# Time mix of four sequences in an unrolled, changed order, and channel mix weights split once and kept as halves

**Profiler page.** One profiled execution on the slowest core, in us unless ns is written; L12 is line 12 of the kernel. 1 busy time (PEld: TensorE's weight loads), 2 busy tenths in 40 slices (PEclk: granted clock), 3 DMA queues, 4 the chain that ended last, 5 costly groups with the idle time before them and its releaser, 6 DMA issues.

```text
span 1806.5 us, 27124 instructions
## 1 busy us (share of the span) xinstructions
PE 1670.5 (92%) x9270; PEld 1421.0 (79%) x9270; DVE 1160.2 (64%) x2175; ACT 1031.4 (57%) x1809; POOL 511.3 (28%) x648
## 2 busy tenths in 40 slices
PE   3888999999999999999898999999999999999996
PEld 2666778877777777778776788988989898989895
DVE  5998622257776776687765765666666666666652
ACT  5465553336666666666664444565656556565652
POOL 3444210101222111223122021343434343343432
PEclk9999999999999999999999999999999999999998
DMA  5565548873465444665327336676767676767671
GB/s 190 159 210 200 149 142 248 239 216 88 118 181 131 118 115 120 167 174 119 111 84 186 106 134 210 216 256 226 242 231 246 228 254 225 259 223 252 231 239 24
DMA packets 114615, 328.21 MB, mean 182 GB/s; under 512 B 29663, under 2 KB 29663, under 8 KB 100770
## 3 DMA queue, kind: packets, MB, share of 16 engines
q1 hardware_dynamic: 94242, 287.42, 48.4%
q0 software_dynamic: 15696, 31.21, 9.6%
q10 hardware_dynamic: 4592, 8.52, 1.3%
HBM read 264.31 MB, written 68.94 MB: 184 GB/s over the span
## 4 chain that ended last, share of the span: by engine, by line
PE 61%; DVE 7%; ACT 6%; issue 4%; POOL 1%; DMA 0%; ACTq 0%; DVEq 0%; POOLq 0%
PE bank L53 17%; PE bank L54 17%; PE bank L55 17%; PE bank L2186 2%; PE bank L2172 1%; DVE hd_a L1969 1%; PE bank L2217 1%; PE bank L2214 1%; PE bank L2216 1%; DVE hd_masked L2028 1%; ACT hd_relu L1817 1%; ACT hd_a_hi L1837 1%; PE bank L2725 1%; DVE ex_w_lo L2622 1%; DVE hd_p_lo L2035 1%
## 5 line engine op out<-in xcount | busy, mean ns | idle before, releaser
L2622 DVE TENSOR_TENSOR ex_w_lo<-ex_stage,ex_w_hi 128x1024 fp32r<-128x1024 f32 x207 | 248.5, 1235 | 171.3 <-ACT ex_w_hi L2532 166.6
L1740 POOL TENSOR_SCALAR_AFFINE_SELECT hd_p_full<-hd_p_full 128x128 f32<-128x128 f32 (+1 forms) x192 | 93.1, 494 | 437.3 <-ACT hd_p_full L1867 437.1
L2458 POOL TENSOR_TENSOR ex_a_lo<-ex_a,ex_a_hi 128x256 fp32r<-128x256 f32 x128 | 92.6, 747 | 292.7 <-ACT ex_a_hi L2554 292.6
L53 PE MATMUL bank<-ex_x_hi_a,ex_w_hi 128*128 128x256 f32 x512 | 145.0, 283 | 0.3 <-issue 0.2
L53 PE MATMUL bank<-ex_x_hi_b,ex_w_hi 128*128 128x256 f32 x512 | 144.6, 282 | 0.0
L55 PE MATMUL bank<-ex_x_hi_b,ex_w_lo 128*128 128x256 f32 x512 | 144.1, 282 | 0.0
L55 PE MATMUL bank<-ex_x_hi_a,ex_w_lo 128*128 128x256 f32 x512 | 144.1, 281 | 0.0
L54 PE MATMUL bank<-ex_x_lo_b,ex_w_hi 128*128 128x256 f32 x512 | 144.1, 281 | 0.0
L54 PE MATMUL bank<-ex_x_lo_a,ex_w_hi 128*128 128x256 f32 x512 | 144.0, 281 | 0.0
L2529 ACT ACTIVATE ex_w_hi<-ex_stage 128x1024 fp32r<-128x1024 f32 x134 | 133.8, 1049 | 0.5 <-DMA ex_stage<-in_w_moe 0.5
L53 PE MATMUL bank<-ex_w_hi,ex_a_hi 128*128 128x512 f32 x312 | 126.0, 404 | 0.3 <-DVE ex_w_lo L2622 0.3
(11 more groups left out here) (319 smaller groups left out, 4996.1 us busy)
## 6 DMA issues: line engine op xcount, KB each, us to landing
ex_stage<-in_w_moe SPq DMA_DIRECT2D x69, 1536.0 KB, 6.8
first_w<-in_w_moe SPq DMA_DIRECT2D x23, 1536.0 KB, 6.6
st_qk<-scratch_qk SPq DMA_DIRECT2D x64, 256.0 KB, 3.7
st_raw<-in_w_up SPq DMA_DIRECT2D x64, 256.0 KB, 2.8
st_raw<-in_w_dn SPq DMA_DIRECT2D x64, 256.0 KB, 2.9
st_qk<-scratch_qk SPq DMA_DIRECT2D x128, 64.0 KB, 3.5
scratch_xn<-tm_xn SPq DMA_DIRECT2D x4, 1024.0 KB, 5.6
tm_xn_res<-scratch_xn SPq DMA_DIRECT2D x4, 1024.0 KB, 7.4
```

The source lines that it names most:

```text
L53: pe.matmul(out, lhsT=w_hi, rhs=x_hi, start=first, stop=False)
L1740: pool.affine_select(out=p_full[:, i % 2, at:at + blocks * P], in_=p_full[:, i % 2, at:at + blocks * P], compare_op=ALU.is_ge, fill=0.0, b ...
L2458: pool.tensor_tensor(a_lo[:, chunk.par, m, :], a[:, m, :], a_hi[:, chunk.par, m, :].bitcast(F32), ALU.subtract).then_inc(wide_lo_ready, 1)
L2622: return dve.tensor_tensor(dst, src, hi.bitcast(F32), ALU.subtract)
```

**Starting point.**

| what | value |
|---|---|
| time, median of 3 runs | 1813.09 us |
| profiled execution: its own time, its span | 1808.28 us, 1806.5 us |
| busy: TensorE, VectorE, ScalarE, GpSimd | 92%, 64%, 57%, 28% |
| granted TensorE clock, mean | 0.983 of full speed |
| 45 to 220 us (time mix, projections): TensorE, VectorE busy | 152.06, 146.18 of 175 us |
| 500 to 600 us (heads, channel mix): TensorE, VectorE, ScalarE busy | 92.70, 73.08, 67.44 of 100 us |
| 1100 to 1790 us (experts): TensorE busy | 682.86 of 690 us |
| HBM read and written | 264.31 and 68.94 MB |

**Computes.**

```python
xn = layernorm(x);  out = x + attn_ref(xn) + ffn_ref(xn)

# attn_ref: time mix, then channel mix, for each of B = 4 sequences
x1  = ln(x, ln1_g, ln1_b);  xln = ln(x1, tm_g, tm_b);  xs = shift(xln)
mix = xln * time_first + xs * (1.0 - time_first)
v   = xln @ Wv;  r = sigmoid(mix @ Wr)
vmix = einsum('bth,th->bh', v, dec)[:, None, :]
x2  = x + r * (vmix @ Wo + bo)
xc  = ln(ln(x2, ln2_g, ln2_b), cm_g, cm_b);  xcs = shift(xc)
kc  = square(relu(xcs @ Wck));  vc = kc @ Wcv      # Wck 512x2048, Wcv 2048x512
rc  = sigmoid(xc @ Wcr)
return x2 + rc * vc

# ffn_ref: 16 heads of causal attention (rmsnorm, q, k, v, softmax, Wo, residual),
# then 8 experts of which each token takes 2 (silu(x Wg) * (x Wu)) Wd, and the residual
```

**Modification.** In time mix the loops over sequences are written out and the order of each engine's work is changed: the first sequence normalises the second one's rows ahead of its time sums and residual, the second sequence has an order of its own, TensorE turns the next rows between the matmuls of r and the time row (first sequence) or before the last tile of the gate (the others), the time row of the first sequence goes to another bank, and the wide copy of vmix has its own buffer in place of a part of xcT. ScalarE's, GpSimd's and the DMA queue's lists are reordered to match. In channel mix only the first sequence's slices and the proj slices are split; after the split the halves are stored to two scratch tensors, and the other three sequences load both halves of a slice (512 KB) straight into the buffers that the matmuls read: the next up slice when its buffer's up piece is done, the next four down slices when the last piece of the block before is done.

```diff
@@ -132,6 +131,7 @@
         vecs = sb("vecs", [P, 8, HC])
         one_minus_tf = sb("one_minus_tf", [P, HC])
         vmix = sb("vmix", [P, HC])
+        vmix_wide = sb("vmix_wide", [P, HC, P])
         bo_row = sb("bo_row", [1, H])
         ones_row = sb("ones_row", [1, P])
         steps_left = sb("steps_left", [P, S])
...
+        def row_bank(b):
+            return HC - 1 if b else HC
+
         tokens = "(j p) h -> p j h"
...
                     dve.tensor_tensor_reduce(steps_left[:, :], psum[m][:, :], decay[:, m, :], 1.0, 0.0, ALU.mult,
                                              ALU.add, vmix[:, m:m + 1]).then_inc(vmix_step, 1)
                 dve.wait_ge(vmix_step, b * (HC + 1) + HC)
...
@@ -734,31 +762,54 @@
                     dve.tensor_tensor(k_lo[:, m, :], psum[m][:, :], k_hi[:, m, :].bitcast(F32),
                                       ALU.subtract).then_inc(k_lo_ready, 1)

-            def sequence(b, before, more, more2):
-                if more:
+            def first_sequence():
+                first_scales_x(1)
+                norm_x1(1)
+                time_sums(0)
+                second_scales_x(1)
+                low_w(2)
+                gated(0)
+                residual(0)
+                mixed(1)
+                first_moments_x2(0)
+
+            def second_sequence():
+                time_sums(1)
+                norm_x2(0)
+                second_scales_x2(0)
+                first_moments_x(2, True)
+                gated(1)
+                first_scales_x(2)
+                norm_x1(2)
+                second_scales_x(2)
+                residual(1)
+                first_moments_x2(1)
+                first_moments_x(3, True)
+                mixed(2)
+
+            def sequence(b):
+                if b + 1 < B:
                     first_scales_x(b + 1)
-                if before:
-                    norm_x2(b - 1)
-                time_sums(b, before)
-                if before:
-                    scales(C, b * STATS_C, (b - 1) * 2 + 1)
-                if more:
+                norm_x2(b - 1)
+                time_sums(b)
+                second_scales_x2(b - 1)
+                if b + 1 < B:
                     norm_x1(b + 1)
                 else:
                     mean(0)
+                gated(b)
+                if b + 1 < B:
+                    second_scales_x(b + 1)
                 residual(b)
                 first_moments_x2(b)
-                if more2:
+                if b + 2 < B:
                     first_moments_x(b + 2, True)
-                if more:
+                if b + 1 < B:
                     mixed(b + 1)

             dve.memset(ones_row[:, :], 1.0).then_inc(consts_ready, 1)
             for c in range(HC):
                 dve.memset(xT[:, c, 0:1], 0.0).then_inc(consts_ready, 1)
...
-
-            def sequence(b, before):
-                if before:
-                    v(b)
-                    pe.wait_ge(rc_ready, b * TT)
+            def rc(b, tiles=range(TT)):
+                by_token(2, xc_hi, xc_lo, xc_lo_ready, b * HC, rc_done, tiles)
+
+            def sequence(b):
+                v(b)
+                if b == 0:
+                    pe.wait_ge(w_lo_ready, 2)
                 r(b)
+                if b == 0:
+                    pe.wait_ge(vmix_step, HC)
+                    turn_x(b + 1)
+                    pe.wait_ge(const_in, 16 * N_CONST)
+                    pe.wait_ge(res_loaded, 16)
+                if b > 1:
+                    turn_xc(b - 1)
                 time_row(b)
-                if before:
-                    pe.wait_ge(r_ready, b * TT + TT)
+                if b == 1:
                     turn_xc(b - 1)
-                turn_x(b + 1, True)
-                if before:
-                    rc(b - 1)
+                    pe.wait_ge(w_lo_ready, 3)
+                if b and b + 1 < B:
+                    rc(b - 1, range(TT - 1))
+                    turn_x(b + 1)
+                    rc(b - 1, range(TT - 1, TT))

             def turn_xs(b):
                 pe.wait_ge(xs_ready, b * TT + TT)
                 for c in range(HC):
-                    if b == 0:
-                        if c == HC - 1:
-                            pe.wait_ge(x2_step, (B - 1) * 2 * TT + TT)
+                    if b == 0 and c == row_bank(B - 1):
+                        pe.wait_ge(x2_step, (B - 1) * 2 * TT + TT)
...
+    split_at = {w: n for n, w in enumerate(split)}
+    down_blocks = [o[0:3] for o in order if o[0] != "up" and o[3] == 0]
     proj_at = [order.index(("proj", b, 0, 0)) for b in range(B)]
...
         o_hi = sb("o_hi", [P, O_SLOTS, S], F32R)
         buffers.lend(buffers.OVER_UPS)
-        up_hi = sb("up_hi", [P, DEEP, HC, P], F32R)
-        up_lo = sb("up_lo", [P, DEEP, HC, P], F32R)
+        up = sb("up", [P, DEEP, 2, HC, P], F32R)
+        up_hi, up_lo = up[:, :, 0], up[:, :, 1]
         buffers.lend(buffers.OVER_DOWNS)
-        down_hi = sb("down_hi", [P, DEEP, H], F32R)
-        down_lo = sb("down_lo", [P, DEEP, H], F32R)
+        down = sb("down", [P, DEEP, 2, H], F32R)
+        down_hi, down_lo = down[:, :, 0], down[:, :, 1]
         acc = sb("acc", [P, TT, H])
         gate = sb("gate", [P, 2, H])
...
@@ -1628,11 +1691,47 @@

         @block.sync
         def _(sp):
-            def load_slice(w):
-                kind, b, c, m = slices[w]
+            def load_slice(n):
+                kind, b, c, m = split[n]
                 src = {"up": d["w_up"][c * DEEP + m], "down": d["w_dn"][c * DEEP + m],
                        "proj": d["w_o"][m]}[kind]
-                sp.dma_start(raw[:, w % RAW, :], src).then_inc(raw_in[w % RAW], 16)
+                sp.dma_start(raw[:, n % RAW, :], src).then_inc(raw_in[n % RAW], 16)
+
+            def keep_halves(n):
+                kind, b, c, m = split[n]
+                if kind == "up":
+                    sp.dma_start(d["up_halves"][c * DEEP + m],
+                                 up[:, m].rearrange("p u k n -> p (u k n)").bitcast(F32)).then_inc(up_kept[m], 16)
+                if kind == "down":
+                    sp.dma_start(d["down_halves"][c * DEEP + m],
+                                 down[:, m].rearrange("p u n -> p (u n)").bitcast(F32)).then_inc(down_kept[m], 16)
+
+            def follow_split(n):
+                sp.wait_ge(w_lo_ready, n + 1)
+                keep_halves(n)
+                if n + RAW < len(split):
+                    load_slice(n + RAW)
+
+            def load_next_up(k):
+                kind, b, c, m = order[k]
+                b, c = divmod(b * CHUNKS + c + 1, CHUNKS)
+                if 0 < b < B:
+                    sp.wait_ge(up_done, ups_before[k] + 1)
+                    if b == 1 and c == 0:
+                        sp.wait_ge(up_kept[m], 16 * CHUNKS)
+                    sp.dma_start(up[:, m].rearrange("p u k n -> p (u k n)").bitcast(F32),
+                                 d["up_halves"][c * DEEP + m]).then_inc(up_in[m], 16)
+
+            def load_next_downs(k):
+                at = down_blocks.index(order[k][0:3]) + 1
+                kind, b, c = down_blocks[at] if at < len(down_blocks) else ("none", 0, 0)
+                if kind == "down" and b:
+                    sp.wait_ge(sum_done, sums_before[k] + 1)
+                    for m in range(DEEP):
+                        if b == 1 and c == 0:
+                            sp.wait_ge(down_kept[m], 16 * CHUNKS)
+                        sp.dma_start(down[:, m].rearrange("p u n -> p (u n)").bitcast(F32),
...
-                act.wait_ge(raw_in[w % RAW], w // RAW * 16 + 16)
+            def weight(n):
+                kind, b, c, m = split[n]
+                act.wait_ge(raw_in[n % RAW], n // RAW * 16 + 16)
                 if kind == "up":
-                    n = (b * CHUNKS + c) * DEEP + m - DEEP
-                    if n >= 0:
-                        act.wait_ge(up_done, n + 1)
+                    if c:
+                        act.wait_ge(up_done, c * DEEP + m - DEEP + 1)
+                        act.wait_ge(up_kept[m], 16 * c)
                     dst = up_hi[:, m, :, :].rearrange("p k n -> p (k n)")
                 else:
                     k = order.index((kind, b, c, 0))
                     if sums_before[k]:
                         act.wait_ge(sum_done, sums_before[k])
+                        act.wait_ge(down_kept[m], 16 * (c if kind == "down" else CHUNKS))
                     dst = down_hi[:, m, :]
-                act.activation(dst, raw[:, w % RAW, :], ACT.Copy).then_inc(w_hi_ready, 1)
+                act.activation(dst, raw[:, n % RAW, :], ACT.Copy).then_inc(w_hi_ready, 1)

             def begin(k):
...
@@ -2218,8 +2322,11 @@
                                      stop=(place == 1 and kt == TT - 1))
                 last.then_inc(heads_done, 1)

-            def up(k, b, c, m):
-                pe.wait_ge(w_lo_ready, slice_at["up", b, c, m] + 1)
+            def up_piece(k, b, c, m):
+                if b == 0:
```

(149 more changed lines are left out.)

110 lines of the change are left out of this document (62 added, 48 removed).

**Predicted.** TensorE, busy for 92% of the span, was taken to carry the time. Taking 8 us from time mix and 12 us from the heads with channel mix gave 1813 - 8 - 12 = 1793 us, range 1774 to 1811.

**Effect.** New time over old: 0.9964, so close to no change.

| | kernel before | changed kernel |
|---|---|---|
| median of 20 runs, us | 1813.55 (1807.43 to 1815.78) | 1806.3 (1802.5 to 1813.44) |
| ratio, with its 95% interval | | 0.9964 [0.9954, 0.9974] |
| profiled execution: its own time, its span, us | 1808.28, 1806.5 | 1806.42, 1804.7 |
| VectorE, ScalarE busy, us | 1160.2, 1031.4 | 1106.8, 981.3 |
| HBM read, written, MB | 264.31, 68.94 | 289.47, 85.72 |

The kernel became faster by 0.36%, some 7 us, where 20 us were forecast; 1806.3 us lies inside the range, but the gain is a third of the one that was named.

The account below looks back on a forecast made before the run.

Parts of the forecast that it names:

- 8 us from time mix: Time mix, before about 220 us: reordered work takes back about 8 us of TensorE's waits for normalised rows.
- 12 us from the heads: Heads with channel mix, 400 to 1100 us: 96 fewer splits take 12 us of some 50 us TensorE idle time.
- the traffic of the kept halves: Channel mix: 16.8 MB written and 50 MB loaded where 25 MB were; no time for it in the sum.
- the 20.6 us: Time mix: TensorE's four waits for normalised rows after the first, 47.3 - 26.7 = 20.6 us.
- It mostly fits: Channel mix: four down slices of halves land in about 9 us, while four up pieces take about 19 us.
- What the prediction feared: Channel mix: 12 later blocks each wait 2 us for down halves, freed engines give nothing, 1829 us; slower had chance 0.12.

**Why the prediction was wrong.**

The direction was right and the sum was not: 8 us from time mix and 12 us from the heads were forecast, and the kernel went from 1813.55 to 1806.3 us. Two steps carry the gap of some 13 us: the 8 us of time mix did not come, and the traffic of the kept halves, which the sum put at nothing, costs 4 to 6 us.

**The main cause.** The time mix order gave nothing. With the new time mix alone the kernel took 1814.78 us, ratio 1.0011 [1.0001, 1.0021]. The step that failed is the one by which starting the second sequence's normalisation early takes 8 us out of the 20.6 us that TensorE waits for normalised rows after the first. That start did what it should: in the traces the second time row ends at 90.9 us, where the kernel before has 96.7. Then it is given back. The new list of VectorE puts the third sequence's first moments (the statistics that its normalisation needs; 3.2 us, 91.7 to 94.9) and a gate product (2.5 us) ahead of that sequence's normalisation. In VectorE's timeline of the changed kernel:

```profile
91.73 2.47 DVE L634 BATCH_NORM_STATS2 tm_stats<-tm_x_in 128x6 f32<-128x512 f32 x4
...
94.80 2.47 DVE L721 TENSOR_TENSOR tm_x<-tm_x,bank 128x512 f32<-128x512 f32 x4
```

The normalisation behind them then ran beside GpSimd's work and was slowed by some 3 us more (last section). So TensorE, which by the new order does three tiles of the gate ahead of this turning, waits 4.07 us for the rows, turns them at 114.4 us (at 105.9 us in the kernel before, with no gate tile ahead), and starts the third sequence's matmuls at 121.6 us beside 120.4. Earlier, from 55.7 to 63.2 us, VectorE had waited 7.45 us for the time row with nothing in its list that it could do. With those moments moved into that hole and the product moved behind the normalisation, and nothing else altered, the third sequence's matmuls started at 114.9 us and the kernel took 1799.74 us beside 1807.62 us for the changed kernel on the same chip. So 7.9 us by the medians (6.3 us by the means of six runs each), about the forecast term, were there, and the order of VectorE's list, with what it makes run side by side, is what lost them. The prediction had noted that VectorE is dense in this stage and did not follow its list as far as the third sequence.

A second loss in the same stage is less certain. In the third and fourth sequence TensorE turns rows before the time row and waits there 4.03 and 2.5 us for a sigmoid that ScalarE does behind a normalisation. With the old order of these two alone put back the kernel took 1802.11 us, ratio 0.9953 [0.9938, 0.9967], which can't be told from the changed kernel's 0.9964; the trace shows 4.3 us of the wait coming back one step later, for GpSimd's low halves.

**The term of the heads was mis-sized.** The prediction took 12 us out of TensorE's idle time in the heads with channel mix, as VectorE and ScalarE no longer split 96 slices. The work that was to vanish vanished to the microsecond: 65.9 us of VectorE's, with 48 splits left of 144. With the kept halves alone, on the old time mix, the kernel became 4.5 us faster, ratio 0.9975 [0.9964, 0.9987], not 12. The traffic takes 4 to 6 us of what is missing (below). The traces put the gain into the heads (first to last scores matmul), 527.0 us as the mean of five kernels with kept halves beside 535.6 us as the mean of two without, and take 1 to 2 us back in the tail. The step that failed is that TensorE's waits for VectorE are waits for a busy VectorE. From the first scores to the experts these waits add up to 48.4 and 49.5 us in the two traces without kept halves, to 42.0 to 46.1 us in the five with them, and to 42.0 us where the halves were neither stored nor loaded: some 5 to 7 us less. In the tail, from the last scores matmul to the experts, they went from 13.4 to 13.0 us, while VectorE's busy time there fell from 124.7 to 99.5 us. Many are the end of a chain through ScalarE and VectorE, in which the splits filled a hole: VectorE's idle time ahead of the low halves of the squared rows rose by 24 us, from 9.2 us in this line of the kernel before to 33.4 us in the changed kernel (330 to 1110 us):

```profile
L2007 DVE TENSOR_TENSOR hd_a_lo<-hd_a,hd_a_hi 128x512 fp32r<-128x512 f32 x64 | 44.4, 694 | 9.2 <-ACT hd_a_hi L1837 4.4
```

One such place in VectorE's timeline, in the kernel before and then in the changed kernel (start, us, line, operation [idle before, releaser]):

```profile
633.66 0.69 DVE L1969 SCALAR_TENSOR_TENSOR hd_a<-bank,hd_relu 128x512 f32<-128x512 f32 x1 [1.10 <-ACT hd_relu L1817]
634.26 0.68 DVE L1962 TENSOR_TENSOR hd_down_lo<-st_raw,hd_down_hi 128x512 fp32r<-128x512 f32 x1
635.04 0.69 DVE L2007 TENSOR_TENSOR hd_a_lo<-hd_a,hd_a_hi 128x512 fp32r<-128x512 f32 x1
635.65 0.42 DVE L2028 CUSTOM_DVE_ANT_0 hd_masked<-bank,causal 128x256 bf16<-128x256 f32 x1
```

```profile
634.36 0.69 DVE L2072 SCALAR_TENSOR_TENSOR hd_a<-bank,hd_relu 128x512 f32<-128x512 f32 x1 [1.14 <-ACT hd_relu L1919]
635.75 0.69 DVE L2111 TENSOR_TENSOR hd_a_lo<-hd_a,hd_a_hi 128x512 fp32r<-128x512 f32 x1 [0.70 <-ACT hd_a_hi L1940]
636.36 0.42 DVE L2132 CUSTOM_DVE_ANT_0 hd_masked<-bank,causal 128x256 bf16<-128x256 f32 x1
```

The split of 0.68 us is gone, and in its place VectorE idles 0.70 us for ScalarE's high half. The row maximum starts 1.99 us behind the start of the square in one and 2.00 us in the other. TensorE's wait for it, in TensorE's timelines of the two kernels, is the same:

```profile
636.13 0.49 PE L2196 MATMUL bank<-ident,hd_row_max 128*4 128x128 f32 x3 [1.06 <-DVE hd_row_max L2028]
```

```profile
636.84 0.60 PE L2300 MATMUL bank<-ident,hd_row_max 128*4 128x128 f32 x4 [1.06 <-DVE hd_row_max L2132]
```

Over the whole heads, TensorE waited 20.9 us for row maxima before and 18.6 us after (18.6 to 20.5 us in the five traces with kept halves), while VectorE's busy time fell from 393.4 to 363.2 us. The Trainium skill, "Perfetto Trace Analysis", section "Optimization Strategy", says to find the gaps of the engine in question and what blocks it, and then to make that dependency start sooner or complete faster; the trace agrees in so far as 30 us less of VectorE's other work, which did not block the row maximum, took at most 2.3 us off the waits for it.

**The traffic was priced at nothing.** The prediction's "It mostly fits", from the time in which four down slices land, has no term in its sum. It held for the down slices: no wait for their halves shows in the traces. But the kernel with the halves neither stored nor loaded, which multiplies with whatever its buffers hold, took 1800.55 us, ratio 0.9936 [0.9924, 0.9949], so the traffic costs 4 to 6 us. It shows in the tail: 187.4 us without it, 190.7 to 192.9 us with it. TensorE's wait for the first rows that the experts gather is 0.5 us without it and 1.5 to 2.3 us with it; most of the rest is TensorE's own busy time, 174.4 us beside 175.8 to 177.5 us at a granted clock of 0.99 beside 0.97 to 0.98. What lowers the clock there was not isolated. That the kernel without traffic is 11.6 us faster than the kernel before, close to the 12 us of the term, is in part luck: it also drops the raw loads of the kernel before, and only 5 to 7 us of it are the waits for VectorE that the term was taken from. What the prediction feared, 2 us of waiting for down halves in each of 12 blocks, did not come.

**What stays open.** The two halves of the change measured by themselves multiply to 0.9986, and the whole to 0.9964 and, again, 0.996. The intervals just meet, and no stretch of the traces explains the difference. In the altered list of VectorE two edits and GpSimd's timing act together, and their shares were not measured.

**What to carry to other kernels.**

Freeing VectorE shortens a wait of TensorE for it only by the work that stands in the chain that ends there; before counting freed work as gain, look at the instruction in VectorE's timeline ahead of the wait and ask what it waited for itself. When work is moved to the front of one sequence, follow the busiest engine's list through the next sequence too: here 5.7 us of work that landed ahead of the next normalisation helped to give the gain back, and a hole of 7.45 us stood open for it. Loads that no engine waits for can still cost time, here 4 to 6 us with their stores, some of it in the small gather of the stage behind them; they want a term in the sum.

**What the runs showed of the hardware.**

Instructions of VectorE that read two inputs from SBUF took longer beside a subtraction of GpSimd. The same four instructions of VectorE, first in the changed kernel, where GpSimd subtracts from the same moment on, and that work of GpSimd, then in the kernel with the moments in the hole, where they are done before GpSimd starts (timelines):

```profile
97.39 6.89 DVE L653 SCALAR_TENSOR_TENSOR tm_t<-tm_x_in,tm_mv,tm_rows 128x512 f32<-128x512 f32 x4
```

```profile
97.39 6.34 POOL L368 TENSOR_TENSOR tm_xc_lo<-tm_xcT,tm_xc_hi 128x512 fp32r<-128x512 f32 x4 [0.78 <-ACT tm_xc_hi L478]
```

```profile
93.82 2.74 DVE L653 SCALAR_TENSOR_TENSOR tm_t<-tm_x_in,tm_mv,tm_rows 128x512 f32<-128x512 f32 x4
```

6.89 beside 2.74 us, or 4.15 us more. In the altered list the four instructions right behind them meet GpSimd instead and take 3.74 us, where they take 2.73 us in the changed kernel, so some 3 us of the delay of the third sequence's rows were this, and part of the 7.9 us that the altered list won is a better meeting with GpSimd. The four instructions of statistics behind those, which read one input, were not slowed: they took 2.47 us beside the same work of GpSimd (from 100.25 us, altered list), and 2.47 us where GpSimd was idle (from 87.72 us). The Trainium skill, "SBUF — State Buffer", section "SBUF: two separate sides", states that the port pair which VectorE and GpSimd share is an exclusive lock, taken by a VectorE operation with two SBUF inputs against a GpSimd operation that reads SBUF; the trace agrees, with the first four operations, which have two such inputs, taking 4.15 us more.

Turning 16 blocks took TensorE 1.97 us right behind other matmuls and 3.40 to 3.68 us behind waits of 3.8 to 7.05 us. The granted clock was 1.00 of full speed in a turning of 1.97 us (2.4 GHz), and 0.50 and 0.56 in those of 3.67 and 3.40 us (1.2 GHz for all or most of it). So a wait ahead of a turning can cost more than itself: where the third sequence's wait of 4.07 us fell away with the altered list, the turning became 1.7 us shorter too, 5.8 us in all.
